# Gated cross-attention on one core: the gate weight kept once between two places for keys, and whole-batch loads of x into two raw buffers

### What does this kernel compute?

```python
# x: (16, 512, 512)  ctx: (16, 77, 512)  mask: (16, 512)  all float32
qp = x @ Wq + bq
kp = ctx @ Wk + bk
vp = ctx @ Wv + bv
w = softmax(einsum('bqd,bkd->bqk', qp, kp) / sqrt(512))
a = einsum('bqk,bkd->bqd', w, vp)
gate = concatenate((qp, a), -1) @ Wg + bg
out = (a * mask[..., None]) * sigmoid(gate) + x
```

### What was edited?

`ws` becomes one buffer with a row of 336 columns: keys of even batches on the left, the gate weight in the middle, keys of odd batches on the right. Even batches multiply columns 0 to 296, odd batches columns 40 to 336, so the widths of the matmuls stay 296 and 294; in odd batches the scores follow the gate columns in the result. The two copies of the gate weight go. The clearing of the second place for keys is put ahead of the end of the second stage.

`x_raw` becomes two buffers. From batch 2 on, a batch is loaded by one transfer of 1 MB: batch 2 when all products of the second stage are done, batch 3 and later ones when the low parts of the batch two before are made. The row `u_row` loses its own room; until the right places for keys are cleared, it lies in them as 16 runs of 32 numbers (128 bytes) in each partition, and the dot products that read it go by such runs.

```diff
-        ws = [sb("ws0", C0, [P, 2, C, 2, HN], F32R), sb("ws1", A0 + 2 * C * MKEYS, [P, 2, C, 2, HN], F32R)]
+        ws = sb("ws", C0, [P, 2, C, 2, HW], F32R)      # HW = HN + HK + 1
+        gate_w = ws[:, :, :, :, HK + 1:HN]
-        x_raw = sb("x_raw", G0, [P, C, L])
+        x_raw = [sb("x_raw0", G0, [P, C, L]), sb("x_raw1", A0 + 2 * C * MKEYS, [P, C, L])]
-        u_row = sb("u_row", H0 + 2048, [P, D])
+        u_row = ws[:, :, :, :, HN:HN + 32].bitcast(F32).rearrange("p s c h n -> p (s c h) n")
+        def gate_cols(b):
+            return slice(0, HN - HK - 1) if b % 2 else slice(HK + 1, HN)
+        def raw_of(b):
+            return x_raw[(b + 1) % 2 if b else 0]
-            sync.dma_start(u_row[:, :], row(u_dram[0])).then_inc(u_in, 16)
+            sync.dma_start(u_row, row(u_dram[0]).rearrange("p (g n) -> p g n", n=32)).then_inc(u_in, 16)
+            def load_xT_all(b):
+                sync.dma_start(raw_of(b)[:, :, :], io["xT"][b]).then_inc(xT_all[b % 2], 16)
             load_rows(0, 1)
+            sync.wait_ge(job_done, NJ)
+            load_xT_all(2)
             load_vext(1)
-                if n - 1 < NT - 2 * T:
-                    sync.wait_ge(xT_lo, C + n)
-                    load_xT((n - 1) // T + 2, ((n - 1) % T,))
+                if n % T == 2 and n // T + 3 < B:
+                    sync.wait_ge(xT_lo, C * (n // T + 2))
+                    load_xT_all(n // T + 3)
...
-                            last = pe.matmul(ps[:, h, 2 * h:HN], xT[b % 2][:, s, c, q], ws[b % 2][:, m, c, h, 2 * h:HN],
+                            cols = slice(HK + 1, HW - 2 * h) if b % 2 else slice(2 * h, HN)
+                            out = slice(0, HN - 2 * h) if b % 2 else cols
+                            last = pe.matmul(ps[:, h, out], xT[b % 2][:, s, c, q], ws[:, m, c, h, cols],
...
-                act.wait_ge(xT_in[c], 16 * (b + 1))
-                act.activation(xT[b % 2][:, HI, c], x_raw[:, c], ACT.Copy).then_inc(xT_hi, 1)
+                if b >= 2:
+                    act.wait_ge(xT_all[b % 2], 16 * (b // 2))
+                else:
+                    act.wait_ge(xT_in[c], 16 * (b + 1))
+                act.activation(xT[b % 2][:, HI, c], raw_of(b)[:, c], ACT.Copy).then_inc(xT_hi, 1)
...
-                if n == 1:
-                    dve.wait_ge(job_done, NJ)
-                    dve.tensor_copy(ws[1][:, HI, :, :, HK + 1:HN], ws[0][:, HI, :, :, HK + 1:HN]).then_inc(ws_copied, 1)
...
-                pool.tensor_copy(ws[b % 2][:, :, :, 0, 0:HK], mt[:, :, :, b * SK:b * SK + HK]).then_inc(mt_placed, 1)
-                pool.tensor_copy(ws[b % 2][:, :, :, 1, 2:2 + H1], mt[:, :, :, b * SK + HK:b * SK + S]).then_inc(mt_placed, 1)
+                for h, count in enumerate((HK, H1)):
+                    at = HN if b % 2 else 2 * h
+                    pool.tensor_copy(ws[:, :, :, h, at:at + count], mt[:, :, :, b * SK + h * HK:b * SK + h * HK + count]).then_inc(mt_placed, 1)
...
-            pool.wait_ge(job_done, NJ)
-            pool.memset(f32(ws[1][:, :, :, :, 0:HK + 1]), 0.0).then_inc(ws_cleared, 1)
-            pool.tensor_copy(ws[1][:, LO, :, :, HK + 1:HN], ws[0][:, LO, :, :, HK + 1:HN]).then_inc(ws_copied, 1)
+            pool.wait_ge(dots_made, DOT["sb", SB_ORDER[-1]] + 1)
+            pool.memset(f32(ws[:, :, :, :, HN:HW]), 0.0).then_inc(ws_cleared, 1)
             pool.wait_ge(ws_cleared, 2)
-            pool.wait_ge(ws_copied, 2)
             place_mt(1)
```

More of the change, by code:

```diff
@@ L28 @@
 HN = HK + 1 + D // 2
+HW = HN + HK + 1
 MKEYS = B * SK
@@ L77 @@
 C0 = B0 + 4096
-D0 = C0 + 2 * 2 * C * HN
+D0 = C0 + 2 * 2 * C * HW
 E0 = D0 + 2 * C * KEYS
@@ L101, in build @@
         flat = psum[:, :, :].rearrange("p i n -> p (i n)")
-        scores_ps = [flat[:, at:at + 2 * (D + 2)].rearrange("p (h n) -> p h n", h=2)[:, :, 0:HK] for at in (4 * D, 0)]
+        even_scores_ps = [flat[:, at:at + 2 * (D + 2)].rearrange("p (h n) -> p h n", h=2)[:, :, 0:HK] for at in (4 * D, 0)]
+        scores_ps = [even_scores_ps, [ps[:, :, HN - HK - 1:HN - 1] for ps in main_ps]]
         u_dram = nc.dram_tensor("u_dram", [2, D], F32, kind="Internal").ap()
@@ L145, in build @@
         btot_row = sb("btot_row", H0 + 1536, [P, D])
-        u_row = sb("u_row", H0 + 2048, [P, D])
[L147 to L161, removed]
+        u_row = ws[:, :, :, :, HN:HN + 32].bitcast(F32).rearrange("p s c h n -> p (s c h) n")
+        ident = sb("ident", H0 + 2048, [P, P])
+        mask_c = sb("mask_c", H0 + 2176, [P, NT])
+        half_mask = sb("half_mask", H0 + 2240, [P, NT])
+        sb_c = sb("sb_c", H0 + 2304, [SK, B])
+        sb_dot = sb("sb_dot", H0 + 2320, [S, B])
+        wqbk_c = sb("wqbk_c", H0 + 2336, [P, C])
+        u_c = sb("u_c", H0 + 2344, [P, C])
+        gb_c = sb("gb_c", H0 + 2352, [P, C])
+        bg_c = sb("bg_c", H0 + 2360, [P, C])
+        btot_c = sb("btot_c", H0 + 2368, [P, C])
+        bqbk = sb("bqbk", H0 + 2376, [P, 1])
+        out_factor = sb("out_factor", H0 + 2384, [P, T])
+        negmax = sb("negmax", H0 + 2408, [P, T])
+        rowsum = sb("rowsum", H0 + 2392, [P, T])
+        rinv = sb("rinv", H0 + 2400, [P, T])
         qk_in = [sem(f"qk_in{c}") for c in range(C)]
@@ L171, in build @@
         vext_in = [sem(f"vext_in{i}") for i in range(2)]
+        xT_all = [sem(f"xT_all{i}") for i in range(2)]
         xT_in = [sem(f"xT_in{c}") for c in range(C)]
@@ L186, in build @@
         xT_hi, xT_lo = sem("xT_hi"), sem("xT_lo")
-        ws_cleared, ws_copied, mt_placed = sem("ws_cleared"), sem("ws_copied"), sem("mt_placed")
+        ws_cleared, mt_placed = sem("ws_cleared"), sem("mt_placed")
         sb_filled, sb_out, sb_in = sem("sb_filled"), sem("sb_out"), sem("sb_in")
@@ L274, in load_xT @@
                 for c in chunks:
-                    sync.dma_start(x_raw[:, c], io["xT"][b, :, c]).then_inc(xT_in[c], 16)
+                    sync.dma_start(x_raw[0][:, c], io["xT"][b, :, c]).then_inc(xT_in[c], 16)
+            def load_xT_all(b):
+                sync.dma_start(raw_of(b)[:, :, :], io["xT"][b]).then_inc(xT_all[b % 2], 16)
             def store_v(k):
@@ L524, in _ @@
             for c in range(C):
-                job_hi_of(("wqg", c), ws[0][:, HI, c, :, HK + 1:HN], bank[bank_of(J["wqg", c])].rearrange("p (h n) -> p h n", h=2))
+                job_hi_of(("wqg", c), gate_w[:, HI, c], bank[bank_of(J["wqg", c])].rearrange("p (h n) -> p h n", h=2))
             act.wait_ge(dots_made, DOT["wqbk", C - 1] + 1)
@@ L557, in _ @@
                     for c in range(2):
-                        act.dma_start(x_raw[:, c], io["xT"][1, :, c]).then_inc(xT_in[c], 16)
+                        act.dma_start(x_raw[0][:, c], io["xT"][1, :, c]).then_inc(xT_in[c], 16)
                     vT_hi_of(k)
@@ L578, in x_part @@
                     act.wait_ge(tanh_made, n - 2)
-                act.activation(gx[:, n % 3, :].rearrange("p (h n) -> p h n", h=2), main_ps[n % 2][:, :, HK + 1:HN], ACT.Copy).then_inc(gx_made, 1)
+                act.activation(gx[:, n % 3, :].rearrange("p (h n) -> p h n", h=2), main_ps[n % 2][:, :, gate_cols(n // T)], ACT.Copy).then_inc(gx_made, 1)
             def exps(n):
@@ L659, in ctx_dot @@
                 dve.wait_ge(ctx_in[b // 4], 16)
-                dot(("sb", b), ctx_rows[b // 4][0:S, b % 4, :], u_row[0:S, :], sb_dot[:, b:b + 1])
+                dot(("sb", b), ctx_rows[b // 4][0:S, b % 4, :].rearrange("p (g n) -> p g n", n=32), u_row[0:S], sb_dot[:, b:b + 1])
             def add_bv(k):
@@ L684, in _ @@
             for c in range(C):
-                job_lo_of(("wqg", c), ws[0][:, LO, c, :, HK + 1:HN], bank[bank_of(J["wqg", c])].rearrange("p (h n) -> p h n", h=2),
-                          ws[0][:, HI, c, :, HK + 1:HN])
+                job_lo_of(("wqg", c), gate_w[:, LO, c], bank[bank_of(J["wqg", c])].rearrange("p (h n) -> p h n", h=2),
+                          gate_w[:, HI, c])
             dve.wait_ge(brow_in, 32)
@@ L757, in softmax_max @@
                     dve.wait_ge(exp_made, 2 * (n - 1))
-                dve.scalar_tensor_tensor(sc[:, i, :].rearrange("p (h k) -> p h k", h=2), scores_ps[i], -SCALE,
+                dve.scalar_tensor_tensor(sc[:, i, :].rearrange("p (h k) -> p h k", h=2), scores_ps[b % 2][i], -SCALE,
                                          sb_row[:, :, :, b], ALU.mult, ALU.add).then_inc(sc_made, 1)
@@ L840, in xT_lo_of @@
                     pool.wait_ge(xT_hi, b * C + c + 1)
-                    lo(xT[b % 2][:, LO, c], x_raw[:, c], xT[b % 2][:, HI, c], xT_lo)
+                    lo(xT[b % 2][:, LO, c], raw_of(b)[:, c], xT[b % 2][:, HI, c], xT_lo)
             def place_mt(b):
@@ L855, in _ @@
             pool.wait_ge(qk_lo, 2 * C)
-            pool.memset(f32(ws[0][:, :, :, :, 0:HK + 1]), 0.0).then_inc(ws_cleared, 1)
+            pool.memset(f32(ws[:, :, :, :, 0:HK + 1]), 0.0).then_inc(ws_cleared, 1)
             for c in range(C):
```

### Where does the old version spend its time?

The page is one execution under the profiler, slowest core; times in us unless marked ns, Lnnn a source line. Parts: engine busy times, 40 slices in busy tenths (PEclk is TensorE's granted clock), DMA queues, the critical chain, the costliest instruction groups (busy, mean ns, idle before and its releaser), DMA issues.

```text
span 397.0 us, 7380 instructions
## 1 busy us (share of the span) xinstructions
PE 389.0 (98%) x2386; PEld 357.3 (90%) x2386; DVE 269.9 (68%) x648; ACT 228.6 (58%) x586; POOL 136.7 (34%) x131
## 2 busy tenths in 40 slices
PE   8999999999999999999999999999999999999993
PEld 5889987888889899999999999999999999999992
DVE  4787539665337676777777777677677677677676
ACT  4744233223427567667666666666666666766653
POOL 0004116534939242423333332433333243242100
PEclk9999999999999999999999999999999999999998
DMA  7996634458989998888979788797888889788122
GB/s 249 387 413 211 152 78 154 190 177 293 255 295 281 336 273 237 265 220 277 243 218 271 222 259 207 279 247 209 264 222 281 195 271 263 194 269 263 69 80 79
DMA packets 43440, 92.78 MB, mean 234 GB/s; under 512 B 5099, under 2 KB 5099, under 8 KB 42763
## 3 DMA queue, kind: packets, MB, share of 16 engines
q1 hardware_dynamic: 42539, 90.75, 75.3%
q10 hardware_dynamic: 864, 1.57, 1.1%
HBM read 65.03 MB, written 27.27 MB: 232 GB/s over the span
## 4 chain that ended last, share of the span: by engine, by line
PE 95%; ACT 2%; DVE 1%; POOL 1%; issue 1%; DVEq 0%; ACTq 0%
PE psum L433 52%; PE psum L353 22%; PE psum L461 4%; PE psum L460 4%; PE psum L466 4%; PE psum L467 3%; PE psum L378 3%; PE psum L446 2%; PE psum L367 1%; PE psum L413 1%; POOL wg L836 1%; ACT tanh_sb L611 1%; DVE gx L782 0%; ACT wg L498 0%; DVE prod_sb L790 0%
## 5 line engine op out<-in xcount | busy, mean ns | idle before, releaser
L433 PE MATMUL psum<-ws,xT 128*128 128x296 f32 (+1 forms) x1536 | 225.3, 301 | 0.0
L433 PEld LDWEIGHTS psum<-ws,xT 128*128 128x128 f32 x1536 | 216.2, 189 | 5.2
L836 POOL TENSOR_TENSOR xT<-x_raw,xT 128x512 fp32r<-128x512 f32 x64 | 82.5, 1292 | 145.0 <-ACT xT L619 145.0
L782 DVE SCALAR_TENSOR_TENSOR gx<-psum,rinv,gx 128x512 f32<-128x512 f32 x64 | 48.2, 753 | 45.4 <-PE psum L461 45.4
L611 ACT ACTIVATE tanh_sb<-gx 128x512 f32<-128x512 f32 x64 | 40.4, 631 | 49.8 <-DVE gx L782 49.8
L790 DVE SCALAR_TENSOR_TENSOR prod_sb<-tanh_sb,psum 128x512 f32<-128x512 f32 x64 | 44.0, 688 | 26.0 <-ACT tanh_sb L611 26.0
L579 ACT ACTIVATE gx<-psum 128x512 f32<-128x512 f32 x64 | 38.4, 600 | 38.4 <-DVE sc L758 38.4
L804 DVE SCALAR_TENSOR_TENSOR out_sb<-prod_sb,out_factor,x_rows 128x512 f32<-128x512 f32 x64 | 50.3, 785 | 0.4 <-issue 0.3
L619 ACT ACTIVATE xT<-x_raw 128x512 fp32r<-128x512 f32 x60 | 37.1, 619 | 2.5 <-PE psum L433 2.5
L353 PE MATMUL psum<-wv,ctxT 128*128 128x512 f32 x120 | 30.0, 399 | 0.0
L353 PE MATMUL psum<-wg,vT 128*128 128x512 f32 x120 | 29.6, 393 | 0.1
(11 more groups left out here) (79 smaller groups left out, 425.8 us busy)
## 6 DMA issues: line engine op xcount, KB each, us to landing
x_rows<-in_x SPq DMA_DIRECT2D x32, 512.0 KB, 6.8
out_y<-out_sb SPq DMA_DIRECT2D x64, 256.0 KB, 2.6
x_raw<-in_xT SPq DMA_DIRECT2D x62, 256.0 KB, 5.3
v_dram<-v_st SPq DMA_DIRECT2D x20, 512.0 KB, 3.6
v_ext<-v_dram SPq DMA_DIRECT2D x32, 320.0 KB, 5.9
v_ext<-v_dram SPq DMA_DIRECT2D x16, 192.0 KB, 6.9
ctxT_raw<-in_ctxT SPq DMA_DIRECT2D x4, 640.0 KB, 10.6
ctx_rows<-in_ctx SPq DMA_DIRECT2D x4, 640.0 KB, 6.9
```

Source lines behind the costliest of these rows:

```text
L433: last = pe.matmul(ps[:, h, 2 * h:HN], xT[b % 2][:, s, c, q], ws[b % 2][:, m, c, h, 2 * h:HN], start=(c == 0 and (s, m) == PRODUCTS[0]), s ...
L782: dve.scalar_tensor_tensor(gx[:, n % 3, :], vgate_ps[n % 2][:, :], rinv[:, n % T:n % T + 1], gx[:, n % 3, :], ALU.mult, ALU.add).then_inc( ...
L836: pool.tensor_tensor(dst, src, f32(hi_), ALU.subtract).then_inc(made, 1)
```

### How long did it take before?

| what | value |
|---|---|
| median time | 399.2 us |
| profiled execution: time, span | 398.82 us, 397.0 us |
| TensorE matmul busy | 389.0 us, 98% |
| VectorE, ScalarE, GpSimd busy | 68%, 58%, 34% |
| main product (L433) | 1536 matmuls, 225.3 us |
| DMA | 92.78 MB, mean 234 GB/s |
| mean granted TensorE clock | 0.996 |
| copy of the high gate weight on VectorE (L817) | 1.74 us, begins at 118.98 us |

### Faster or slower?

Change in run time: +0.32%.

The changed kernel takes 400.51 us (median of 22 executions, 399.22 to 401.18), the kernel before beside it 398.88 us (22 executions, 397.96 to 399.93). The ratio is 1.0032, 95% interval 1.0024 to 1.0040, so about 1.3 us slower; the two medians lie 1.6 us apart. The profiled execution of the changed kernel took 399.35 us, with a span of 397.5 us, 0.5 us above that of before; it is one of the faster of its 22. So the two traces hold only a part of the loss, and the experiments had to find the rest. The 22 times fall mostly in two groups: eight from 399.22 to 399.65 us and twelve from 400.49 to 401.18.

A forecast was written before the change was run, and what follows sets the result against it. The prediction took the kernel, where the change acts, to be bound by TensorE almost without gaps. Only the 0.80 us gap at batch 2 counted, other terms being nothing: 399.2 - 0.8 = 398.4 us, range 397.2 to 399.8.

The forecast's parts named there:

- the pace of 4.28 us a tile: Main stage, 138.87 to 344.31 us: TensorE passes 48 tiles at 4.28 us each; matmuls unchanged, so this pace should stay.
- The gap of 0.80 us at batch 2: Main stage, 129.51 to 138.87 us: two tiles take 9.36 instead of 8.56 us; the second raw buffer removes the 0.80 us.
- there long before 132 us: Batch 2's load, with the second raw buffer: asked for around 118 to 121 us and landed long before 132 us.
- The copies of the weight: Gate weight copies on GpSimd (1.90 us at 121.2 us) and VectorE go; TensorE had no gap behind either, worth nothing.
- SyncE's longer waits: SyncE stands longer before some stores; output rooms are reused four tiles later, about 17 us, so no cost.
- row u in short runs: Second stage: 2048 short packets arriving after 65.0 us would stall VectorE and TensorE, about 401 us; chance of slower 0.13.
- The sum, -0.8 us: Whole kernel: 399.2 - 0.8 = 398.4 us, all from the gap at batch 2; a fifth of a per cent.

### Why was the prediction wrong?

The forecast was 398.4 us, 0.8 us faster than 399.2, with a range of 397.2 to 399.8; measured were 400.51 us, against 398.88 for the kernel before beside it, a ratio of 1.0032 (1.0024 to 1.0040).

**The main cause is where the rows of the shared weight lie in SBUF.** With 1344 bytes from row to row and the operand of odd batches starting at column 40, 32 bytes past a multiple of 64, a tile of an odd batch takes TensorE 4.308 to 4.327 us instead of 4.280, with the same number and widths of matmuls and the same granted clock of 1.00. Over 61 tiles, even and odd, the chain of work that ended last grows by 1.23 us, which turns a gain of 0.80 us into a loss. When all batches read the left columns, every tile from batch 1 on took 4.285 to 4.288 us, that chain was 0.83 us shorter than the changed kernel's and the kernel took 398.88 us, ratio 1.0004 (0.9992 to 1.0015), as before the change. When rows were put 1408 bytes apart with 8 spare columns ahead, the chain was 1.47 us shorter and the kernel took 399.06 us, ratio 0.9997 (0.9980 to 1.0015).

Step by step:

- *The matmuls keep their number and widths, so the pace of 4.28 us a tile should stay.* This is the step that failed. Number and width stayed and the pace did not: 61 tiles took 262.31 us, where at 4.280 us each they would take 261.08. The 4.280 us of before had been read as a fact of the matmuls, and was one of matmuls and rows together. Neither the transfers (with the old loads put back, four odd tiles still took 17.28 us against 17.12 for four even ones) nor the place of the result in PSUM (with it the same for all batches, the 61 tiles still took 262.31 us) had a part in it.
- *The gap of 0.80 us at batch 2 is a late transfer, and a second raw buffer removes it.* Right in cause and size, but two readings in it were not. The load of the first chunk of batch 2 had been issued at 127.08 us, not at 130.00, behind SyncE's wait for the last stores of the values, and landed 7.5 us later, at 134.6. And batch 2 was not there long before 132 us: its 1 MB, asked for at 120.98 us, landed at 131.4, 0.6 us before ScalarE began to split it at 131.94. ScalarE did not wait, and with the old loads put back into the changed kernel the chain grew by 0.77 us. The size is not fixed: in the kernel before with one dot product moved the gap was about 0.4 us larger.
- *The copies of the weight were worth nothing, and SyncE's longer waits cost nothing.* Right as far as the traces show: TensorE has no wait behind either. SyncE did wait 67.5 us in all in front of the new transfers.
- *The one way to a slower kernel was to be row u in short runs, landing too late.* It did not happen: it landed after 4.5 us instead of 3.8, 13 us before its first reader. The time did come out slower, by a way that was not named.
- *The sum, -0.8 us.* In the two traces it is -0.80 for the gap and +1.23 for the pace, so +0.43, and the spans differ by 0.5 us. The medians lie 1.6 us apart (by the ratio, 1.3), so about 1 us more lies elsewhere, mostly in other executions of the changed kernel than its profiled one, which took 399.35 us. At least a good part of it goes to a tie of VectorE and GpSimd in the value stage: a dot product and a subtraction start within 10 ns, and where GpSimd wins, the dot product takes 1.83 us instead of 0.69 and TensorE waits 1.0 us. The tie existed before the change (there the dot product took 0.69 us and GpSimd 1.85). With the tied dot product moved one step on, the changed kernel took 399.74 us (ratio 1.0024, 1.0013 to 1.0035) instead of 400.51 (1.0032, 1.0024 to 1.0040), and none of its ten times was above 400.40 us, where 12 of 22 had been; the intervals overlap, so the share of the tie is an indication and not a firm number.

What stays open: how often the kernel before lost that tie, since only one trace of it unedited is there, and so whether the change made the tie worse at all. With the dot product moved so that both kernels paid 0.6 us for it, they came out 0.67 us apart instead of 1.6, but about 0.4 us of that may be the larger gap at batch 2 in the kernel before with this edit. Open too is how the place of a row slows TensorE: the start matters with rows 1344 bytes apart (with the weight moved by 32 bytes, the even batches took 17.29 us for four tiles and the odd ones 17.12 to 17.17), and did not with rows 1408 apart, where the buffers behind the weight had moved by 1024 bytes as well.

### What carries over to other kernels?

Where an engine is busy for 98% of the span, a change that moves its operands in memory can change its pace with instructions that look the same in every other way; compare the distance from start to start of equal tiles before and after, since 0.04 us in 4.3 is invisible in busy shares (98% in both kernels) and decides here. If a layout has to be changed, time a padded version of it beside the plain one: here 16 more columns to a row brought the time back to that of the kernel before, 399.06 us against 398.92 beside it. And where medians differ by more than the traces do, look for two instructions that start together and share something, and take more than one trace.

### What was not expected of the hardware?

- The same 24 matmuls of 296 and 294 columns with their companions take from 4.256 to 4.330 us a tile, depending on where the moving operand's rows lie: 4.280 with rows 1184 bytes apart, 4.286 at 1344 bytes from the row's start, 4.308 to 4.327 at 1344 bytes from column 40 in every second batch, 4.256 to 4.294 at 1408 bytes. In each kernel a pattern settles after the first batches and comes back every eight or sixteen tiles to within about 2 ns, also from trace to trace with the same rows.
- The place of the result in PSUM, two columns on or not, made no difference: 262.31 us for 61 tiles in both.
- A tie within 10 ns between VectorE and GpSimd is decided one way or the other from run to run (three of seven traces went to GpSimd), and the loser pays 0.55 us (GpSimd, 1.84 instead of 1.29) or 1.14 us (VectorE, 1.83 instead of 0.69).
